# Attention in which ScalarE sums part of each softmax row, before a written-out FFN stage

**Profile.** The page is one execution under the profiler, slowest core; times in us unless marked ns, Lnnn a source line. Parts: engine busy times, 40 slices in busy tenths (PEclk is TensorE's granted clock), DMA queues, the critical chain, the costliest instruction groups (busy, mean ns, idle before and its releaser), DMA issues. The chain is left out here.

```text
span 4640.8 us, 78782 instructions
## 1 busy us (share of the span) xinstructions
PE 4498.4 (97%) x23224; PEld 2727.0 (59%) x23224; DVE 3152.5 (68%) x5553; ACT 2392.8 (52%) x4812; POOL 3393.1 (73%) x1730
## 2 busy tenths in 40 slices
PE   6879999999999999999999999999999979999998
PEld 4546666666566566665666666566666635444566
DVE  4468887788778878877887788778878832522222
ACT  1326666666566666665666566566656643100111
POOL 1329999899889888988998899889988940188011
PEclk9979999999999999999999999999999989999999
DMA  4221111010010001100100010011111022142464
GB/s 154 78 89 42 40 44 31 20 40 22 21 38 22 23 20 39 25 21 20 38 24 21 20 40 22 21 38 24 26 39 43 19 64 67 57 138 78 146 194 102
DMA packets 198973, 232.92 MB, mean 50 GB/s; under 512 B 101181, under 2 KB 101181, under 8 KB 198016
## 3 DMA queue, kind: packets, MB, share of 16 engines
q1 hardware_dynamic: 172880, 186.19, 13.8%
q0 software_dynamic: 14848, 17.12, 1.7%
q10 hardware_dynamic: 10800, 24.25, 1.5%
HBM read 132.17 MB, written 86.07 MB: 47 GB/s over the span
## 5 line engine op out<-in xcount | busy, mean ns | idle before, releaser
L600 POOL TENSOR_TENSOR pool_sum<-pool_sum,probs 128x1024 f32<-128x1024 f32 x1152 | 2754.4, 2391 | 243.1 <-ACT probs L648 150.7
L753 DVE TENSOR_REDUCE chunk_max<-ps_max 128x1 f32<-128x512 f32 x4096 | 2509.7, 682 | 576.1 <-PE ps_max L662 574.8
L648 ACT ACTIVATE probs<-ps_s 128x512 f32<-128x512 f32 x4096 | 2066.8, 624 | 604.6 <-PE ps_s L669 604.3
L669 PE MATMUL ps_s<-q_ext,k_ext 98*128 98x512 f32 x4096 | 1707.4, 417 | 16.9 <-issue 15.5
L662 PE MATMUL ps_max<-k_ext,q_ext 96*128 96x512 f32 x4096 | 1650.2, 405 | 14.4 <-DVE chunk_max L753 9.5
L662 PEld LDWEIGHTS ps_max<-k_ext,q_ext 96*128 96x128 f32 x4096 | 1267.8, 310 | 169.6 <-DVE chunk_max L753 28.4
L669 PEld LDWEIGHTS ps_s<-q_ext,k_ext 98*128 98x128 f32 x4096 | 778.0, 190 | 472.6 <-issue 449.2
L677 PE MATMUL ps_acc<-probs,v_ext 128*32 128x512 f32 x8192 | 988.2, 600 | 1.0 <-ACT probs L648 1.0
L677 PEld LDWEIGHTS ps_acc<-probs,v_ext 128*32 128x32 f32 x8192 | 214.1, 109 | 439.5 <-issue 438.2
L600 POOL TENSOR_TENSOR pool_sum<-probs 128x1024 f32<-128x1024 f32 x128 | 304.0, 2375 | 180.2 <-ACT probs L648 180.0
L690 PE MATMUL ps_s<-probs,v_ext 128*32 128x512 f32 x2560 | 351.3, 592 | 1.0 <-POOL pool_sum L600 1.0
(11 more groups left out here) (168 smaller groups left out, 2480.6 us busy)
## 6 DMA issues: line engine op xcount, KB each, us to landing
acc_parts<-acc_copy SPq DMA_DIRECT2D x512, 64.0 KB, 2.0
q_ext<-q_part SPq DMA_DIRECT2D x384, 64.0 KB, 1.9
q_part<-early SPq DMA_DIRECT2D x16, 1024.0 KB, 5.6
x_ring<-x SPq DMA_DIRECT2D x64, 256.0 KB, 2.7
wg<-in_L_ffn_w_gate_dram SPq DMA_DIRECT2D x16, 704.0 KB, 5.2
wu<-in_L_ffn_w_up_dram SPq DMA_DIRECT2D x16, 704.0 KB, 7.4
xg<-blank SPq DMA_DIRECT2D x16, 529.0 KB, 3.3
slot_rows<-xg SPq DMA_DIRECT2D x16, 529.0 KB, 3.9
```

Source lines behind the costliest of these rows:

```text
L600: pool.tensor_tensor(pool_sum[n][:, :], before[:, :], probs[i][:, :], ALU.add).then_inc(pool_step, 1)
L648: act.activation(probs[j][:, m * BLK:(m + 1) * BLK], ps_s[:, place_of(kt, first), :], ACT.Exp, scale=SCALE).then_inc(exp_done, 1)
L669: pe.matmul(ps_s[:, place_of(kt, first), :], k_ext[:, kt * P:(kt + 1) * P], q_ext[v][:, :], start=True, stop=True).then_inc(s_done, 1)
L753: ve.tensor_reduce(chunk_max[n][:, i // CHUNKS, i % CHUNKS:i % CHUNKS + 1], ps_max[:, i % 4, :], AX.X, ALU.max).then_inc(max_done, 1)
```

**Starting point.**

| what | value |
|---|---|
| median of 3 runs | 4641.28 us (4637.46 to 4643.66) |
| the profiled execution, its own time | 4642.48 us |
| its span | 4640.8 us |
| PE busy | 4498.4 us (97%) |
| DVE busy | 3152.5 us (68%) |
| ACT busy | 2392.8 us (52%) |
| POOL busy | 3393.1 us (73%) |
| from 2000 to 2500 us: PE, DVE, ACT, POOL busy | 494.16, 400.21, 315.07, 439.49 us |
| granted TensorE clock in that stretch | 0.99 |

**Task.**

```python
qkv = x @ w_attn
q = qkv[..., :H * hd].reshape(B, T, H, hd).transpose(0, 2, 1, 3)     # H = 16, hd = 32, T = 4096
k = qkv[..., H * hd:(H + 1) * hd].reshape(B, T, 1, hd).transpose(0, 2, 1, 3)
v = qkv[..., (H + 1) * hd:].reshape(B, T, 1, hd).transpose(0, 2, 1, 3)
...
scores = jnp.matmul(q, jnp.swapaxes(k, -1, -2)) * hd ** (-0.5)
attn = jax.nn.softmax(scores, axis=-1)
out = jnp.matmul(attn, v)
```

**Patch.** The exponentials of the first four steps (1024 keys, kept in the scores' orientation) no longer go into POOL's sum or TensorE's. In their place ACT sums them in the other orientation: it reads the first two banks of each tile's maximum products (128 queries, 1024 keys), takes the exponential with its bias at the maximum of these 1024 keys, and accumulates along the row; a factor, the exponential of the difference to the full maximum, is applied later. POOL adds the exponentials of steps 4 to 14 and TensorE multiplies four 512-wide halves with ones where it multiplied twelve. DVE reduces the first two banks of a tile in one operation of 1024 elements. The sum products move from step 5 to step 9, the maximum product goes ahead of the score product within a step, the merge is split into four pieces, the multiplication with the inverse sums moves from DVE to POOL, and SyncE carries two more small moves in each unit.

The diff, cut to its core:

```diff
@@ -49,14 +49,19 @@
 RING = 3
 EVENTS = KT + 1
 VISIT = 1
-SUM_VISIT = 5
+SUM_VISIT = 9
 SUM_AT = 2 * (SUM_VISIT + 1)
 O_STEP = 3
-POOL_PAIRS = 11
+COUNT_STEP = 5
+POOL_FIRST = 4
+POOL_LAST = 14
+POOL_STEPS = POOL_LAST - POOL_FIRST
+REDUCES = 28
+POOL_SCALES = 5
 O_UNITS = (2, 3, 4, 5)
 O_LAST = 6
 CHUNKS = T // BLK
-MERGES = {(0, 5): (0, 1), (0, 9): (2,), (1, 5): (3,)}
+MERGES = {(0, 5): (0,), (0, 9): (1,), (0, 13): (2,), (1, 1): (4,), (1, 5): (3,)}
 
 
...
@@ -490,6 +503,10 @@
 
         def tail_sum_event():
             return UNITS * EVENTS - 1
+
+        def reduced(i):
+
+            return i + 1 if i < 0 else i // CHUNKS * (CHUNKS - 1) + max(1, i % CHUNKS)
 
         SUM_PLACE = (RING - 1 + SUM_AT) % RING
         TAIL_PLACE = RING - 1
...
-            def finish(u, v, n, copied_sums):
-
+            def move_acc(u, v, n, g):
                 sp.wait_ge(acc_copied, u + 1)
-                move(acc_copy[n], acc_parts, v, HD, acc_moved[n])
+                move(acc_copy[n], acc_parts[g], v, HD, acc_moved[n])
+
+            def move_sums(v, n, g, copied_sums):
                 sp.wait_ge(exp_done, copied_sums)
-                move(sum_copy[n], sum_parts, v, 1, sum_moved[n])
+                move(sum_copy[n], sum_parts[g], v, 1, sum_moved[n])
+
+            def move_first(u, v, n, g):
+                sp.wait_ge(factor_ready, u + 1)
+                for k, src in enumerate((first_sum[n], factor[n])):
+                    sp.dma_start(first_parts[g][v * HD:(v + 1) * HD, k, :], src[:, :]).then_inc(first_moved[n], 16)
 
             def unit(b, s, first, last):
                 u, v, n = b * H + s, s % HPI, s % 2
@@ -559,13 +582,17 @@
                     if not (last and s + HPI - 1 >= H):
                         sp.wait_ge(s_done, event(u - 1, KT - 1, isinstance(u, int) and u == 1) + 1)
                         load_queries(u + HPI - 1, before)
-                    finish(u - 1, before, 1 - n, sum_event(u - 1) + 1)
+                    turn_before = (s - 1) // HPI % 2
+                    move_acc(u - 1, before, 1 - n, turn_before)
+                if v == 1 and not (isinstance(u, int) and u == 1):
+                    spread_inverses(b * TURNS + s // HPI)
                 if not (last and s == H - 1):
                     place_maxima(u + 1, (v + 1) % HPI, 1 - n)
+                    move_first(u + 1, (v + 1) % HPI, 1 - n, (s + 1) // HPI % 2)
+                if not first:
+                    move_sums(before, 1 - n, turn_before, sum_event(u - 1) + 1)
                 if last and s <= KC:
                     load_shared(s)
-                if v == 0 and not (isinstance(u, int) and u == 0):
-                    spread_inverses(b * TURNS + s // HPI)
                 if isinstance(b, int) and b == 0:
                     sp.dma_start(xg[s * CAP:(s + 1) * CAP, :].rearrange("(s p) d -> p s d", p=P), blank[:, :, :]).then_inc(blank_stored, 16)
                 elif s == O_LAST:
@@ -577,11 +604,13 @@
                 load_queries(v, v)
             sp.dma_start(wo_sb[:, :, :], w_out.rearrange("(k p) n -> p k n", p=P)).then_inc(wo_loaded, 16)
             place_maxima(0, 0, 0)
+            move_first(0, 0, 0, 0)
             sp.dma_start(x_in[:, :, :], x_tiles[:, 0:TPB, :]).then_inc(xin_loaded, 16)
             sp.wait_ge(blank_ready, NSLOT)
             sp.dma_start(out[T:T + CAP, :].rearrange("(s p) d -> p s d", p=P), blank[:, :, 0:D]).then_inc(blank_stored, 16)
             by_blocks(sp, unit)
-            finish(UNITS - 1, HPI - 1, (UNITS - 1) % 2, tail_sum_event() + 1)
+            move_acc(UNITS - 1, HPI - 1, 1, (TURNS - 1) % 2)
+            move_sums(HPI - 1, 1, (TURNS - 1) % 2, tail_sum_event() + 1)
             spread_inverses(NB * TURNS)
...
@@ -590,27 +619,49 @@
 
         @block.gpsimd
         def _(pool):
+            def scale_first(group, g, old):
+
+                for n in range(2):
+                    pool.wait_ge(first_moved[n], 64 * (group + 1))
+                if old:
+                    pool.wait_ge(sum_merged, group - 1)
+                pool.tensor_tensor(sum_parts[g][:, 4, :], first_parts[g][:, 0, :], first_parts[g][:, 1, :], ALU.mult).then_inc(first_scaled, 1)
+
+            def scale(group, k, projected):
+                pool.wait_ge(inv_spread, 16 * HPI * (group + 1))
+                pool.wait_ge(acc_merged, TPB * (group + 1))
+                if projected is not None:
+                    pool.wait_ge(o_done, projected)
+                pool.tensor_tensor(att_t[:, k, :], weighed[:, :], inv_sum[:, :], ALU.mult).then_inc(att_ready, 1)
+
             def unit(b, s, first, last):
-                u, n = b * H + s, s % 2
-                for i in range(1, POOL_PAIRS):
-                    pool.wait_ge(exp_done, event(u, 2 * i + 1, first) + 1)
+                u, v, n = b * H + s, s % HPI, s % 2
+                turn = s // HPI
+                early = isinstance(b, int) and b == 0
+                if v == 0 and not (early and turn == 0):
+                    scale_first(b * TURNS + turn - 1, (turn - 1) % 2, not (early and turn < 3))
+                for i in range(1, POOL_STEPS + 1):
+                    pool.wait_ge(exp_done, event(u, 2 * (POOL_FIRST + i) + 1, first) + 1)
                     if i >= 2:
-                        pool.wait_ge(pool_step, u * (POOL_PAIRS - 1) + i - 1)
-                    before = probs[0] if i == 1 else pool_sum[n]
-                    pool.tensor_tensor(pool_sum[n][:, :], before[:, :], probs[i][:, :], ALU.add).then_inc(pool_step, 1)
+                        pool.wait_ge(pool_step, u * POOL_STEPS + i - 1)
+                    before = probs[POOL_FIRST] if i == 1 else pool_sum[n]
+                    pool.tensor_tensor(pool_sum[n][:, :], before[:, :], probs[POOL_FIRST + i][:, :], ALU.add).then_inc(pool_step, 1)
+                    if i == POOL_SCALES and v == 1 and not (early and turn == 0):
+                        scale(b * TURNS + turn - 1, (turn - 1) % TURNS, b * TPB if turn == 1 and not early else None)
 
             pool.memset(blank[:, :, :], 0.0).then_inc(blank_zero, 1)
             pool.wait_ge(blank_zero, 1)
             for s in range(NSLOT):
                 pool.iota(blank[:, s, D:D + 1].bitcast(I32), pattern=[[0, 1]], base=T + s * P, channel_multiplier=1).then_inc(blank_ready, 1)
             by_blocks(pool, unit)
+            scale_first(NB * TURNS - 1, (TURNS - 1) % 2, True)
 
         @block.scalar
...
 
             halves = [None, None]
 
+            def sum_first(u, n, t, moved):
+
+
+                act.wait_ge(max_done, u * REDUCES + t * (CHUNKS - 1) + 1)
+                act.activation(first_bias[t % 2][:, :], chunk_max[n][:, t, 0:1], ACT.Copy, scale=-SCALE).then_inc(bias_ready, 1)
+                if moved is not None:
+                    act.wait_ge(first_moved[n], 32 * moved)
+                act.wait_ge(bias_ready, u * TPB + t + 1)
+                act.activation(unused[:, :], ps_max[:, 0:2, :].rearrange("p a n -> p (a n)"), ACT.Exp, bias=first_bias[t % 2][:, :],
+                               scale=SCALE, accum_out=first_sum[n][:, t:t + 1]).then_inc(first_summed, 1)
+
+            def find_factor(u, n):
+                act.wait_ge(below_ready, u + 1)
+                act.activation(factor[n][:, :], below[n][:, :], ACT.Exp, scale=SCALE).then_inc(factor_ready, 1)
+
             def unit(b, s, first, last):
                 u, n = b * H + s, s % 2
                 halves[1 - n] = b * (H // 2) + (s - 1 - (1 - n)) // 2
-                group = b * TURNS + s // HPI if s % HPI == 1 and not (isinstance(b, int) and b == 0 and s == 1) else None
+                group = b * TURNS + s // HPI if s % HPI == 1 and not (isinstance(b, int) and b == 0 and s <= 1 + HPI) else None
                 for j in range(PAIRS):
                     if j % GP == 0 and not first:
                         act.wait_ge(group_weighed, (u - 1) * GROUPS + j // GP + 1)
-                        act.wait_ge(pool_step, (u - 1) * (POOL_PAIRS - 1) + min(j + GP, POOL_PAIRS) - 1)
+                        if j >= POOL_FIRST:
+                            act.wait_ge(pool_step, (u - 1) * POOL_STEPS + min(j + GP - 1, POOL_LAST) - POOL_FIRST)
                     if j == VISIT + 1 and not first:
                         copy_acc(u - 1, 1 - n, group)
+                    if j == PAIRS - LEAD + 1 and not (last and s == H - 1):
+                        find_factor(u + 1, 1 - n)
                     for m in range(2):
                         kt = 2 * j + m
                         if kt == SUM_AT and not first:
@@ -647,9 +716,21 @@
                         act.wait_ge(s_done, event(u, kt, first) + 1)
                         act.activation(probs[j][:, m * BLK:(m + 1) * BLK], ps_s[:, place_of(kt, first), :],
                                        ACT.Exp, scale=SCALE).then_inc(exp_done, 1)
+                    ahead, jj = (1, j + LEAD) if j < PAIRS - LEAD else (2, j + LEAD - PAIRS)
+                    if j % GP == VISIT and not (last and s + ahead >= H):
```

(118 more changed lines are left out.)

**Predicted.** TensorE was taken to bound the attention: 220 us saved, less 60 us (45 of new waits, 15 for start and end), is 160 us less, giving 4481 us, range 4415 to 4590 us.

**After the run.** New time over old: 0.9867, so faster.

The changed kernel takes 4580.52 us (median of 4 runs, 4577.02 to 4581.03), the kernel before 4642.47 us beside it; the ratio is 0.9867 with a 95% interval of 0.9850 to 0.9884. That is 62 us less where 160 were forecast. The profiled execution has a span of 4579.2 us.

What follows compares the result with a forecast made beforehand.

Steps and rivals of the forecast that it cites:

- The gain: TensorE in the attention: eight of twelve products with ones leave each unit, 16 weight loads, 1.72 us, 220 us over 128 units.
- the price of the new waits: TensorE in the attention: 0.35 us of new waits per unit, 45 us in all.
- the ring of three score banks: Group where ACT also copies the accumulator: ACT falls about 0.25 us behind the ring of three.
- The chain that frees the maximum banks: Each group: reduction, bias and exponential end about 2.8 us after the last product; TensorE wants the bank at about 3.0.
- The start and the end: Both ends of the kernel: a slower start and end, 15 us.
- POOL would not bind: POOL in each unit: needs about 25.0 us in a unit of 25.4 us, so it hardly avoids binding.

**Why the prediction was wrong.**

**The gain was sized right.** The attention is 128 units, each one head for 512 queries. The prediction took 1.72 us per unit, 220 us, for eight products with ones fewer, all on TensorE's path. A unit gave 2.58 us to twelve such products before. To the four that are left it gives 0.87 us, measured in the changed kernel with ACT's exponential of 1024 left out. That is 1.71 us less.

**The step that failed is the price of the new waits: 0.35 us per unit was forecast, and 1.10 us per unit was given back (a unit went from 25.91 to 25.29 us instead of 24.19), 141 us instead of 45.** That is the main cause of a saving of 62 us instead of 160. It has three parts.

1. *The order of the two products, which the prediction didn't price.* With the maximum product leading, the first product after each set of values products shows a weight load of 0.31 us in place of 0.19. The same reordering put alone into the kernel before made it 54 us slower (4698.31 against 4644.11 us), and each stretch between two sets of values products went from 5.83 to 5.93 us (from 8.41 to 8.52 us with the products with ones in it). In the changed kernel it is 0.40 us of the 1.10 per unit, 51 us. The list of waits doesn't show it, because a load that nothing hides is counted as work. It can't be taken back alone: with the score product leading, the changed kernel took 4665.10 us. In the stretch with the accumulator copy the scores then come 0.46 us sooner, and ACT takes them up 0.11 us later.

2. *ACT's queue behind its copies.* ACT copies the accumulator in one of a unit's four stretches and the row sums in another. The prediction had TensorE wait 0.25 us for the ring of three score banks behind the first copy. The second copy has the same effect, and that was left out: TensorE waits 0.19 us per unit for exponentials of scores and 0.26 us for the copy of the sums. With both copies cut to 8 of 512 columns a unit took 0.43 us less and the kernel 47 us less (4533.70 us).

3. *The chain that frees the maximum banks.* It is DVE's reduction, ACT's bias, its exponential of 1024 and its read of the accumulated sum. The prediction had it end 2.8 us after the last product, 0.2 us before TensorE wants the banks back at 3.0. That held where ACT makes no copy: 2.76 us against 2.98 (from the product's end at 2005.11). In the stretch with the accumulator copy it missed: the banks are free after 3.02 us (from 2041.39 to 2044.41), TensorE wants them at 2.92, and it waits. There DVE begins its reduction 0.33 us after the product instead of 0.07, since it is still busy with earlier ones. In all, TensorE waits 0.21 us per unit for this chain.

With ACT's exponential of 1024 left out and the rest kept, the kernel took 4499.21 us, 81 us less than the changed one. So parts 2 and 3 together are 0.70 us per unit, and part 1 stays with 0.40. How the 0.70 us divide depends on what is taken away first. With the copies short, 0.43 us go and 0.27 stay. But most of those 0.27 us lie in the two stretches without a copy, where the changed kernel hardly waits: there the chain becomes late only once the copies no longer hold TensorE up. In the changed kernel's own list the waits are 0.45 us for the ring and 0.21 us for the maximum banks. That DVE's backlog decides this is read from the traces; no run changed DVE's work.

**The start and the end** were forecast at 15 us and cost 16. The first score product comes 8.4 us later (337.2 against 328.8 us), and from the last one to the program's end it is 8.0 us longer (881.2 against 873.2 us). In the tail, TensorE's products with ones, first before, then after:
```profile
3771.89 2.34 PE L690 MATMUL ps_s<-probs,v_ext 128*32 128x512 f32 x18 [0.96 <-POOL pool_sum L600]
```
```profile
3710.07 1.07 PE L779 MATMUL ps_s<-probs,v_ext 128*32 128x512 f32 x2 [8.67 <-POOL pool_sum L648]
```
POOL now adds the exponentials of steps 4 to 14 instead of 0 to 10 (of 0 to 15), so at the very end TensorE waits 8.67 us for its sum instead of 0.96.

**That POOL would not bind, if only just,** held: from 1500 to 2500 us TensorE doesn't wait for it. The books close: 128 x (1.72 - 1.10) = 79 us, less 16 us, is 63 us, and 62 were measured.

**What to carry to other kernels.**

Work moved from a full engine to one with idle time must fit each stretch between two deadlines, not the average: ACT was busy for 68% of the span and for 85% of the attention. It had room in the two stretches of a unit without a copy, and the two that also held a copy made the full engine wait. When one wait is removed, another can take its place, so the parts measured by taking things away need not be the waits that the whole kernel had. The order of two products changes when their consumers are fed, and also which weight load is exposed after a break in the stream; price both. When a list of waits shows less than the measured loss, compare the distance between the same two instructions in both traces.

**What the runs showed of the hardware that had not been expected.**

A weight load of 128 columns in fp32 takes 190 ns for the score product and 310 ns for the maximum product (98 and 96 rows), and 189 ns for the output projection (128 rows). The first two are hidden in the steady stream, where a product starts every 0.235 us on average, and the difference comes out in full when such a product is the first after a break: 0.46 us to the next product's start instead of 0.34. Where the granted clock is at the lower of its two levels (1.2 GHz; 0.50 from 2045 to 2047 us in the kernel before), both loads take 0.33 us.

ACT's sum along the row comes with an instruction of its own, ACTIVATION_READ_ACCUMULATOR, 192 ns each, which starts about 0.1 us before its exponential's recorded end. The banks are free for TensorE only after it: it ends at 2044.41, 0.1 us after the exponential, and the waiting load starts at 2044.46.
